# A four-layer convolution and attention network: eight passes over all images become one schedule over image pairs, on eight PSUM banks

### What does this kernel compute?

```python
L0:  b = Wb x; c = Wc x; d = Wd x                 # 16 rows of b and c, 256 positions
     out = softmax(b c) d;  x = gamma * out + x
L1:  q, k, v = W_qkv _gn(x) + b                   # 8 heads of 16
     x = x + W_proj softmax(q k / 4) v + b_proj
L2:  t = t + softmax(n n^T) n,  n = _ln_t(t)      # attention with no weights
     n = _ln_t(t);  p = the two highest of softmax(n Wg), scaled to sum 1
     t = t + sum over both p, all 8 experts: gelu((p n) W1 + b1) W2 + b2   # 128 -> 8 x 512 -> 128
L3:  q, k, v from _ln_t(t); q and k rms-normed and rotated; keys j with i - 32 < j <= i
     t = t + softmax(q k / 4) v W_o
     n = _ln_t(t);  t = t + shared silu expert + two of 8 silu experts of width 64
```

### Which lines change?

The stages and their barriers are gone. One unrolled schedule of 224 steps holds all four layers of the four pairs, and each engine goes through it in order. Tables give the step at which each piece of each pair begins. The 128 blocks of the feed-forward stage stand one in a step, from step 36 on, with the down product 7 steps behind the up product; attention of single images (a half of four heads in a step, nine steps for an image), the layer 2 attention, the projections and the norms of other pairs stand in the same steps. The small experts use the tiles of the feed-forward stage and stand from step 172 on. Gelu comes in four of eight steps, two blocks in a step, in place. The norms of the tokens, roots and scaling, are all GpSimd's. The extra products that drove the array are gone, as is the copy of layer 2's input by a transfer within SBUF.

The eight banks are given out by a function `take`: the up product alternates between banks 0 and 1, the down sum has bank 2, the four heads of a quad have banks 3 to 6, and all other products (turned shifts, products with values, turned outputs, projections back, turned tiles of norms, layer 2's scores, gates, routers) share bank 7. `take` makes TensorE wait until the bank's former content was read out.

```diff
+FF_AT = 36
+GELU_AT, DOWN_LAG = 5, 7
+Z_RING, H_RING = 8, 6
+L0_AT = (0, 3, 6, 9)
+P1_AT = (8, 12, 30, 44)
+ATT_AT = (9, 13, 17, 21, 33, 41, 49, 57, 89, 97, 121, 129, 153, 161, 185, 189)
+TAIL_AT = (22, 30, 50, 66, 106, 138, 170, 198)
+L2_AT = (27, 37, 61, 77)
+SPREAD_AT = (35, 45, 69, 101)
+END_AT = tuple(FF_AT + FT * (g + 1) + DOWN_LAG for g in range(GROUPS))
+PREP_AT = tuple(FF_AT + FT * g + 45 for g in range(3)) + (177,)
+ROUTER_AT = (113, 145, 177, 205)
+EXPERT_AT = (172, 178, 200, 211)
+LAST = 224
+U_BANK, D_BANK, QUAD_BANK, MISC = (0, 1), 2, 3, (7,)
+XG_BANK, XU_BANK, XW_BANK = (0, 3), (4, 6), 5
...
+            def take(what, i, b=None):
+                if b is None:
+                    b = MISC[turns[0] % len(MISC)]
+                    turns[0] += 1
+                if fills[b]:
+                    pe.wait_ge(bank_emptied[b], fills[b])
+                fills[b] += 1
+                turn_of[what, i] = b, fills[b]
+                return bank[b]
+            def turn_tiles(what, i, source, to=None):
+                to = take(what, i, to)
+                for t in range(TILES):
+                    ins = nc.tensor.transpose(to[:, t * P:(t + 1) * P], source(t), ident[:, :])
+                ins.then_inc(filled(what, i)[0], 1)
...
+                to = [take("S", (i, j), QUAD_BANK + j) for j in range(SLOTS)] if a >= IMAGES else [None] * SLOTS
+                if a >= IMAGES:
+                    for j in range(SLOTS):
+                        nc.tensor.matmul(to[j][:, 0:width(a)], identb[:, :], bandb[:, :, :].rearrange("p t s -> p (t s)"),
+                                         start=True, stop=False, skip_group_check=True)
+                for t in range(NT):
+                    for j in range(SLOTS):
+                        if to[j] is None:
+                            to[j] = take("S", (i, j), QUAD_BANK + j)
...
+            def layer2(g, k):
+                if k == 0:
+                    pe.wait_ge(*emptied("l1_xT", g))
+                    for b in range(PAIR):
+                        to = take("l2_S", (g, b))
+                        at = g * W + b * N
+                        for t in range(NT):
+                            ins = nc.tensor.matmul(to[:, t * N:(t + 1) * N], XN_C[:, at + t * P:at + (t + 1) * P], XN_C[:, at:at + N],
+                                                   start=True, stop=True)
+                        ins.then_inc(filled("l2_S", (g, b))[0], 1)
...
+            def ff_up(t):
+                g, f = divmod(t, FT)
+                if f == 0:
+                    pe.wait_ge(*emptied("l2_xT", g))
+                to = take("u", t, U_BANK[t % len(U_BANK)])
+                nc.tensor.matmul(to[:, :], W1[:, f // 4, f % 4 * P:(f % 4 + 1) * P], XN_C[:, pair(g)], start=True, stop=True).then_inc(filled("u", t)[0], 1)
+
+            def ff_down(t):
+                g, f = divmod(t, FT)
+                pe.wait_ge(s_h, t + 1)
+                if f == 0:
+                    take("d", g, D_BANK)
+                ins = nc.tensor.matmul(bank[D_BANK][:, :], W2[:, f, :], h_s[:, t % H_RING, :], start=(f == 0), stop=(f == FT - 1)).then_inc(s_dn, 1)
+
+            def ff_end(g, k):
...
+            prepare()
+            for s in range(LAST):
+                for g in range(GROUPS):
+                    layer0(g, s - L0_AT[g])
+                if s == 0:
+                    prepare_rest()
+                if 0 <= s - FF_AT < TURNS:
+                    ff_up(s - FF_AT)
+                for a in range(2 * IMAGES):
+                    k = s - ATT_AT[a]
+                    if k in (4, 6):
+                        scores_turned(a, k // 2 - 2)
+                    if k in (5, 7):
+                        values(a, k // 2 - 2)
+                    if k == 8:
+                        turn_o(a)
+                for ap in range(2 * GROUPS):
+                    tail(ap, s - TAIL_AT[ap])
+                for g in range(GROUPS):
+                    project1(g, s - P1_AT[g])
+                    prep3(g, s - PREP_AT[g])
+                for a in range(2 * IMAGES):
+                    k = s - ATT_AT[a]
+                    if k in (0, 2):
+                        scores(a, k // 2)
+                    if k in (1, 3):
+                        turn_shifts(a, k // 2)
+                if 0 <= s - FF_AT - DOWN_LAG < TURNS:
+                    ff_down(s - FF_AT - DOWN_LAG)
+                for g in range(GROUPS):
+                    layer2(g, s - L2_AT[g])
+                    if s == SPREAD_AT[g]:
+                        spread_gates(g)
+                    ff_end(g, s - END_AT[g])
+                    route(g, s - ROUTER_AT[g])
+                    expert(g, s - EXPERT_AT[g])
+
...
+            def gelu(t):
+                f = t % FT
+                act.wait_ge(*emptied("u", t))
+                z = z_s[:, t % Z_RING, :]
+                nc.scalar.activation(z, z, ACT.Gelu, bias=b1[:, f:f + 1]).then_inc(s_g, 1)
...
+                        spread_gates(g)
+                    ff_end(g, s - END_AT[g])
+                    route(g, s - ROUTER_AT[g])
+                    expert(g, s - EXPERT_AT[g])
+                k = s - FF_AT - GELU_AT
+                if 0 <= k and k % 8 < 4:
+                    for t in (k // 8 * 8 + k % 8 * 2, k // 8 * 8 + k % 8 * 2 + 1):
+                        if t < TURNS:
+                            gelu(t)
...
+            def hidden(t):
+                pool.wait_ge(s_g, t + 1)
+                if t >= H_RING:
+                    pool.wait_ge(s_dn, t - H_RING + 1)
+                nc.gpsimd.tensor_tensor(h_s[:, t % H_RING, :], z_s[:, t % Z_RING, 0:W], z_s[:, t % Z_RING, W:2 * W], ALU.add).then_inc(s_h, 1)
...
-                        if s < WARM:
-                            for _ in range(2):
-                                ins = nc.tensor.matmul(bank[6][:, :], Wp[:, :], XN_C[:, 0:W], start=True, stop=True)
-                            ins.then_inc(s_warm, 1)
...
-                def steps(i, s, new):
-                    if new:
-                        if exists(i, s - 4):
-                            pe.wait_ge(s_z.sem, s_z.after(i, s - 3))
-                        nc.tensor.matmul(bank[s % 4][:, :], W1[:, s // 4, s % 4 * P:(s % 4 + 1) * P],
-                                         XN_C[:, bass.ds(i * W, W)], start=True, stop=True).then_inc(s_U.sem, 1)
```

More of the change, by code:

```diff
@@ L37 @@
 SLOTS = 4
-TURNED = 2 * SLOTS
 ROWS = HD + 1
@@ L42, with __init__ @@
 FT = EXPERTS * FF // P
+TURNS = GROUPS * FT
 EH = 64
+BLOCKS = 5
 WIN = 32
 KEYS = WIN + P
+PARTS = 3
 NO_KEY = -1.0e30
[L49 to L62, removed]
+FF_AT = 36
[14 more added lines that the diff above has]
+XG_BANK, XU_BANK, XW_BANK = (0, 3), (4, 6), 5
 class Chain:
[L69 to L73, removed]
+    def __init__(self, eng, sem):
+        self.eng, self.sem, self.count = eng, sem, 0
     def __call__(self, ins):
@@ L77, in __call__ @@
         self.count += 1
[L78 to L83, removed]
+        self.eng.wait_ge(self.sem, self.count)
 def bass_conv_attn_hybrid_kernel(nc, A, out):
@@ L92, in sem, with filled, emptied, content @@
             return ctx.enter_context(nc.semaphore(name))
[L94 to L100, removed]
-        bank = [ctx.enter_context(nc.psum_tensor(f"bank{k}", [P, 512], F32)) for k in range(8)]
+        bank = [ctx.enter_context(nc.psum_tensor(f"bank{k}", [P, 512], F32)) for k in range(8)]
+        bank_filled = [sem(f"bank{k}_filled") for k in range(8)]
+        bank_emptied = [sem(f"bank{k}_emptied") for k in range(8)]
+        fills = [0] * 8
+        turn_of = {}
+        def filled(what, i):
+            b, n = turn_of[what, i]
+            return bank_filled[b], n
+        def emptied(what, i):
+            b, n = turn_of[what, i]
+            return bank_emptied[b], n
+        def content(what, i):
+            return bank[turn_of[what, i][0]]
         R = sb("R", [P, TOKENS])
         XN_C = sb("XN_C", [P, TOKENS])
-        XN_T = sb("XN_T", [P, TOKENS])
-        R_C = sb("R_C", [P, TOKENS])
         ident = sb("ident", [P, P])
-        ones = sb("ones", [P, P])
         identb = sb("identb", [P, P], BF16)
         bandb = sb("bandb", [P, 2, KEYS], BF16)
-        band = sb("band", [P, 2, KEYS])
         bandTb = sb("bandTb", [P, 2, KEYS], BF16)
         groups4 = sb("groups4", [P, P])
-        wraw = sb("wraw", [P, 8, P])
         Wbc = sb("Wbc", [P, P])
@@ L176, in bass_conv_attn_hybrid_kernel, with part @@
-        ntmp = sb("ntmp", [P, 2 * TILES * 2 * HEADS])
-        top2 = sb("top2", [P, TOKENS // P, 8])
-        gate = sb("gate", [P, 5, TOKENS // P])
-        y_s = sb("y_s", [P, W])
-        idle = sem("idle")
+        early = sb("early", [P, 6 * 1024])
+        def part(at, size):
+            return early[:, at:at + size]
+        q_s, xT_s = part(0, W), part(512, W)
+        v_s = part(1024, W).rearrange("p (t c) -> p t c", c=P)
+        E0 = part(1536, 1024).rearrange("p (b t n) -> p b t n", b=PAIR, t=NT)
@@ new lines, in bass_conv_attn_hybrid_kernel @@
```

(207 more changed lines are left out.)

1829 lines of the change are left out of this document (743 added, 1086 removed).

### What does the profiler show before the change?

One profiled execution on the slowest core, in us unless ns is written; L12 is line 12 of the kernel. 1 busy time (PEld: TensorE's weight loads), 2 busy tenths in 40 slices (PEclk: granted clock), 3 DMA queues, 4 the chain that ended last, 5 costly groups with the idle time before them and its releaser, 6 DMA issues. The chain is left out here.

```text
span 767.0 us, 11003 instructions
## 1 busy us (share of the span) xinstructions
PE 620.1 (81%) x3298; PEld 340.4 (44%) x3298; DVE 459.8 (60%) x1096; ACT 338.4 (44%) x569; POOL 252.2 (33%) x468
## 2 busy tenths in 40 slices
PE   3783998888557579999899999995448999767997
PEld 2662444555245464434344344433334566453332
DVE  1588345777148637768977977972883565423443
ACT  1441214566324347665575575562442455422222
POOL 5011000222400018775676676672420133410000
PEclk9996797999778579999999999997779999957999
DMA  1147000000010000000000000000000000000000
GB/s 40 28 119 178 1 0 2 1 2 1 2 41 15 0 1 0 1 0 1 1 0 0 0 0 0 0 0 0 0 2 1 2 2 2 1 2 0 14 14 27
DMA packets 11441, 9.59 MB, mean 13 GB/s; under 512 B 4219, under 2 KB 9349, under 8 KB 11397
## 3 DMA queue, kind: packets, MB, share of 16 engines
q1 hardware_dynamic: 11396, 9.04, 4.3%
HBM read 6.94 MB, written 1.05 MB: 10 GB/s over the span
## 5 line engine op out<-in xcount | busy, mean ns | idle before, releaser
L1256 POOL TENSOR_TENSOR h_s<-g_s 128x512 f32<-128x512 f32 x128 | 162.7, 1274 | 95.2 <-ACT g_s L1240 91.0
L1215 DVE TENSOR_TENSOR z_s<-bank,PB 128x1024 f32<-128x1024 f32 x128 | 155.5, 1223 | 55.8 <-PE bank L1182 48.3
L1240 ACT ACTIVATE g_s<-z_s,b 128x1024 f32<-128x1024 f32 x128 | 146.9, 1148 | 84.1 <-DVE z_s L1215 81.9
L1189 PE MATMUL bank<-h_s,W 128*128 128x512 f32 x256 | 131.7, 598 | 6.5 <-ACT y_s L1235 4.1
L1182 PE MATMUL bank<-XN_C,W 128*128 (+1 forms) x256 | 130.2, 592 | 1.1 <-PEq L1112 1.1
L888 DVE TENSOR_REDUCE shiftpad<-bank 128x2 f32<-128x512 f32 (+1 forms) x128 | 72.3, 587 | 66.6 <-PE bank L723 37.0
L871 ACT ACTIVATE ET_all<-bank 128x512 f32<-128x512 f32 (+1 forms) x128 | 59.2, 514 | 89.2 <-PE bank L735 45.3
L1189 PEld LDWEIGHTS bank<-h_s,W 128*128 128x128 f32 x256 | 47.1, 190 | 72.8 <-issue 49.3
L1182 PEld LDWEIGHTS bank<-XN_C,W 128*128 128x128 f32 x256 | 48.1, 190 | 59.2 <-issue 57.0
L937 POOL TENSOR_SCALAR var<-mv 128x2 f32<-128x2 f32 x16 | 3.5, 220 | 173.8 <-DVE mv L926 173.7
L735 PE MATMUL bank<-Qp,Kp 17*128 17x256 f32 x256 | 38.5, 420 | 7.3 <-DVE Qp L899 7.3
(11 more groups left out here) (251 smaller groups left out, 1054.9 us busy)
## 6 DMA issues: line engine op xcount, KB each, us to landing
W<-in_L_ffn_W_dram SPq DMA_DIRECT2D x1, 2048.0 KB, 9.9
xs<-in_x_dram SPq DMA_DIRECT2D x8, 128.0 KB, 2.1
xs<-XN_C SPq DMA_DIRECT2D x8, 128.0 KB, 2.0
out_dram<-y_s SPq DMA_DIRECT2D x4, 256.0 KB, 2.1
Wgate<-in_L_ffn_W_gate_dram SPq DMA_DIRECT2D x1, 256.0 KB, 4.0
Wup<-in_L_ffn_W_up_dram SPq DMA_DIRECT2D x1, 256.0 KB, 4.7
Wdown<-in_L_ffn_W_down_dram SPq DMA_DIRECT2D x1, 256.0 KB, 4.4
wraw<-in_L_conv_W_qkv_dram SPq DMA_DIRECT2D x1, 192.0 KB
```

The lines of the kernel that those rows point to most:

```text
L1189: nc.tensor.matmul(bank[7][:, :], W2[:, f % FT, :], h_s[:, f % RING, :], start=(f % FT == 0), stop=(f % FT == FT - 1)).then_inc(s_D.sem, 1)
L1215: nc.vector.tensor_tensor(z_s[:, s % RING, :].rearrange("p (w n) -> p w n", w=2), bank[s % 4][:, None, :].broadcast_to([P, 2, W]), PB[:, b ...
L1240: nc.scalar.activation(g_s[:, s % RING_G, :], z_s[:, s % RING, :], ACT.Gelu, bias=b1[:, s:s + 1]).then_inc(s_g.sem, 1)
L1256: nc.gpsimd.tensor_tensor(h_s[:, s % RING, :], g_s[:, s % RING_G, 0:W], g_s[:, s % RING_G, W:2 * W], ALU.add).then_inc(s_h.sem, 1)
```

### What were the times without the change?

| what | value |
|---|---|
| time, median of 3 | 768.6 us (763.6 to 781.37) |
| profiled execution, its own time | 768.73 us |
| its span in the trace | 767.0 us |
| TensorE (PE) busy | 620.1 us, 81% of the span |
| VectorE (DVE) busy | 459.8 us, 60% |
| ScalarE (ACT) busy | 338.4 us, 44% |
| GpSimd (POOL) busy | 252.2 us, 33% |
| mean granted TensorE clock | 0.898 |

### What happened to the run time?

Change in run time: +9.7%.

The changed kernel takes 838.9 us (median of 10), the kernel before 772.9 us beside it. Some executions of either kernel fall into a slower state, and over the others the changed kernel takes 1.097 times as long (95% interval 1.091 to 1.104), about 74 us more. It was forecast at 700 us.

The account below looks back on a forecast made before the run. TensorE was taken to bound the kernel: about 570 us of its work plus 130 us of waits (45 at each end, 40 between) gave 700 us, 80% between 645 and 765.

Parts of the forecast that it names:

- 570 us of work at full clock: Whole kernel: TensorE's 620 us, less about 29 us for the clock and 19 us of thrown-away products, gives about 570 us.
- 45 us of idle TensorE at each end of the schedule: Before step 36 and after step 171, where chains without feed-forward blocks leave TensorE idle an estimated 45 us each.
- 40 us between them: Between the two ends, TensorE's waits for read-outs of the one shared bank, estimated at 40 us.
- three slow stretches: Kernel before: two attention stretches at clock 0.86 to 0.87 and layer 2's attention at 0.54, costing about 29 us.
- mostly hidden behind the 1.2 us up and down products: Between the ends: shared-bank read-outs of 0.61 or 0.70 us mostly hide, except where layer 2, gates and norms refill it.
- If a fuller TensorE keeps clock 1.00: Whole kernel: condition for taking about 29 us, the clock's cost in three slow stretches, off TensorE's 620 us.
- The rival named: Some 190 shared-bank fills each stall TensorE 1.9 us behind gelu or gate products, ending near 820 us; any slowdown 0.11.
- 130 us of waits: Whole schedule: TensorE's idle time, 45 us at each end and 40 us in between.
- The throw-away products that the change leaves out: Sixteen thrown-away products of 2 x 0.59 us in the kernel before; dropping them saves 19 us of TensorE's work.

### Why was the prediction wrong?

The main cause of the loss against the kernel before is the single shared PSUM bank, and mostly in the 36 steps before the feed-forward blocks begin. With a second shared bank in those steps alone, and all else as changed, the kernel took 792.6 us in place of 838.9: 46 of the about 74 us by which it is slower. The first up product then starts at about 165 us in place of 210.

The forecast of 700 us was a sum: 570 us of work at full clock, 45 us of idle TensorE at each end of the schedule, 40 us between them, and nothing for the clock. Measured, with the work and the clock estimated as busy time times granted clock, it is 18 us less work, 8 us more idle time at the ends, 50 us more between them, and 98 us for the clock. The last is the largest miss of the sum.

- **The work, about 570 us of TensorE at full clock: nearly right.** It is about 552 us. The forecast took only 29 us off for the clock of the kernel before, in its three slow stretches; over the whole of that kernel it is about 48 us.
- **Read-outs of the shared bank "mostly hidden behind the 1.2 us up and down products": a step that failed.** They were priced only for the stretch where an up and a down product stand between two fills. In the first 210 us there are none, and TensorE takes its products in the order of the program, as its timeline shows: while a fill of the shared bank waits for the read-out of the fill before it, TensorE does nothing else. A pair of layer 0 took 16.5 us from first product to first product, and 10.8 us with two banks. Idle time up to the first up product was 62 us, where 45 were forecast; a second shared bank brought it to 34 us, and what is owed to the clock there from 46 to 32 us. The two make up most of its 46 us.
- **"If a fuller TensorE keeps clock 1.00": the step that failed by most.** TensorE is not fuller in the first stretch but has more gaps (it is idle for 62 of 210 us), and the granted clock there is 0.69 on average and 0.50, its lower level of 1.2 GHz, from 100 to 180 us. About 98 us of busy time are owed to the clock over the whole kernel, where none was allowed for. A part of this comes with the waits: a second shared bank raised the first stretch to 0.76. Not all of it does: with that second bank TensorE was busy for 18.1 of 20 us in the attention of layer 1 (84 to 104 us), and the clock was 0.50 all the same. One throw-away product a step at the two ends raised the first stretch to 0.84 and left the time at 836.0 us. The Trainium skill, "TensorE: Matmul & The Clock Gate", section "A second HAM failure mode: psum-queue depth-cycling", tells of a kernel that cycles through its PSUM banks, where TensorE idles briefly between groups of products and its clock swings between the two levels. The trace agrees only in part: the clock was lower where the waits were more, but from 100 to 180 us it does not swing. What keeps it at 0.50 there stays open.
- **The middle, 40 us of idle TensorE: too little.** It has 90 us over 478 us. The up product's two banks are not the reason (1.4 us of waits), and they are worth having: with one up bank and one shared bank the kernel took 858.8 us. A second shared bank in place of the second up bank saves about 7 us here. The scaling of the norms on GpSimd is not the reason either: put on ScalarE, it left the kernel at 845.3 us; in the middle TensorE's waits for these norms fell from 16 to 9 us, and others grew. Of the other waits in the trace, 12 us are for the router's weights and 9 us for layer 3's queries and keys, both from VectorE; what they cost in time was not taken apart.
- **The rival named, a kernel near 820 us through stalls on the shared bank, named the right bank**, with a chance of 0.11 given to any slower kernel. It was argued with fills behind gelu and gate products, in the middle; the loss lies mostly ahead of them. That its 820 us lie near 838.9 is in part luck: it had stalls in place of 130 us of waits and no cost of the clock, and TensorE is idle for 187 us, with 98 us owed to the clock.
- **The throw-away products that the change leaves out** were counted as 19 us of work to save, and the work did fall by about that. But without them the kernel before took 1.013 times its time (1.004 to 1.023), so there they more than paid for themselves.

With two shared banks throughout, and one bank for the up product, the pipelined kernel takes 786.6 us, still 1.024 times the kernel before (1.018 to 1.031). Its TensorE is idle for 147 us, as before; about 76 us of its busy time are owed to the clock, against 48. That the rest of the loss is this difference is a reading of the windows, and no run isolates it.

### What carries over to other kernels?

When banks are given out to a schedule, ask for each stretch of it which banks are idle there: a bank kept for a later stage (here the second up bank, unused for the first 36 steps) is worth more as a second turn for the products that are a chain now. Price a read-out not by its 0.6 us but by what stands in TensorE's order between two fills of the same bank; where that is nothing, write and read-out add up. And do not grant a stretch the full clock because its stages were merged: the attention of layer 1 had 1.00 in one schedule and 0.50 in another, and neither its busy share nor the waits for banks told which.

### What was not expected of the hardware?

From 100 to 150 us the changed kernel's TensorE is recorded as busy for 41.8 of 50 us, and the granted clock is 0.50 throughout; this stretch is the attention of layer 1, mostly with products of 16 and 17 rows. One more product of 128 x 512 in each step, with 43.5 of 50 us busy, raised it to 0.72:

```profile
100.00:150.00 50.00, 41.80 (x257) 24.83 (x255) 17.84 (x38) 11.15 (x23) 12.19 (x37) 0.50 0.00 1
```

```profile
100.00:150.00 50.00, 43.54 (x252) 20.88 (x253) 13.43 (x25) 10.70 (x22) 12.49 (x31) 0.72 0.00 1
```

The first fence is the changed kernel, the second the one with the throw-away products. Few rows are not enough to explain the low clock. The kernel before runs the same attention with products of the same rows, two heads in a step, and without its throw-away products the clock there is 1.00 from 150 to 195 us:

```profile
150.00:195.00 45.00, 39.20 (x478) 23.32 (x482) 29.50 (x68) 28.52 (x59) 14.83 (x75) 1.00 0.01 2
```

Nor are the waits for the shared bank. With a second shared bank in the steps before the up products, TensorE waits for no read-out of it from 84 to 104 us, in the same attention, and the clock is 0.50:

```profile
84.00:104.00 20.00, 18.11 (x116) 11.13 (x120) 7.18 (x14) 4.88 (x10) 5.68 (x13) 0.50 0.00 1
```

A high recorded busy share did not go with a high clock, and the higher clock that the throw-away products gave did not go with a shorter time. What sets the two schedules apart for the clock no run isolates.
